# Shorter group statistics, a late identity and new instruction orders in a two-layer attention kernel

**Profiler page.** One profiled execution on the slowest core, in us unless ns is written; L12 is line 12 of the kernel. 1 busy time (PEld: TensorE's weight loads), 2 busy tenths in 40 slices (PEclk: granted clock), 3 DMA queues, 4 the chain that ended last, 5 costly groups with the idle time before them and its releaser, 6 DMA issues.

```text
span 56.2 us, 1230 instructions; the slowest of 8 cores (55.2 to 56.2 us)
## 1 busy us (share of the span) xinstructions
PE 51.4 (91%) x479; PEld 38.4 (68%) x479; DVE 38.0 (68%) x104; ACT 30.5 (54%) x60; POOL 5.2 (9%) x14
## 2 busy tenths in 40 slices
PE   2999969989999999999999999999999999999720
PEld 1677647769767588987868888684766677677500
DVE  0561485799999892977259974995979792337740
ACT  2622086153785229629774718974299478586100
POOL 3890372000000000000000000000000000000000
PEclk9999999999999999999999999999999999999999
DMA  0468100000000000000000000000000000001111
GB/s 0 106 91 173 38 0 0 0 0 0 0 12 0 0 0 0 0 0 6 0 0 0 12 0 6 0 0 0 12 0 0 0 0 0 0 1 34 23 23 23
DMA packets 1246, 0.79 MB, mean 14 GB/s; under 512 B 662, under 2 KB 1240, under 8 KB 1240
## 3 DMA queue, kind: packets, MB, share of 16 engines
q1 hardware_dynamic: 1240, 0.70, 6.4%
HBM read 0.57 MB, written 0.13 MB: 13 GB/s over the span
## 4 chain that ended last, share of the span: by engine, by line
PE 85%; DVE 6%; ACT 2%; issue 1%; DVEq 0%
PE o_ps L350 39%; PE pair_b L350 13%; PE pair_a L350 12%; PE pair_c L350 12%; PE t_ps L350 8%; DVE neg_max L350 2%; DVE g_st L350 2%; ACT g_st L350 1%; DVE x_st L350 1%; DVE w_st L350 1%; ACT pack_w L350 1%; ACT o_sb L350 0%; DVE out_sb L350 0%; DVE rec L350 0%; DVEq L167 0%
## 5 line engine op out<-in xcount | busy, mean ns | idle before, releaser
L350 PE MATMUL o_ps<-probs,val 128*64 128x128 f32 x128 | 8.8, 279 | 0.0
L350 PE MATMUL o_ps<-const-bfloat16-1.0 128*128 128x256 bf16 x33 | 7.4, 370 | 1.1 <-PEq L941 1.1
L350 PE MATMUL o_ps<-probs,xv 128*64 128x128 f32 x128 | 8.4, 278 | 0.0
L350 PEld LDWEIGHTS o_ps<-probs,xv 128*64 128x64 f32 x128 | 6.8, 136 | 1.8 <-issue 1.5
L350 DVE TENSOR_REDUCE neg_max<-pair_b 128x1 fp32r<-128x1024 f32 (+1 forms) x6 | 7.3, 1220 | 1.0 <-PE pair_b L350 0.9
L350 ACT ACTIVATE probs<-pair_c 128x1024 f32<-128x1024 f32 x7 | 7.2, 1025 | 1.2 <-PE pair_c L350 1.0
L350 PEld LDWEIGHTS o_ps<-probs,val 128*64 128x64 f32 x128 | 6.8, 136 | 1.4 <-issue 1.0
L350 ACT COPY o_sb<-o_ps 128x128 f32<-128x128 f32 x11 | 2.9, 266 | 8.8 <-PE o_ps L350 8.8
L350 ACT ACTIVATE probs<-pair_a 128x1024 f32<-128x1024 f32 x6 | 6.2, 1025 | 1.3 <-PE pair_a L350 1.1
L350 PEld LDWEIGHTS o_ps<-const-bfloat16-1.0 128*128 128x128 bf16 x33 | 4.4, 138 | 2.6 <-issue 1.1
L350 DVE TENSOR_REDUCE neg_max<-pair_a 128x1 fp32r<-128x1024 f32 (+1 forms) x4 | 4.9, 1220 | 0.3 <-PE pair_a L350 0.3
(11 more groups left out here) (119 smaller groups left out, 85.7 us busy)
## 6 DMA issues: line engine op xcount, KB each, us to landing
pack_a<-pack_a_in SPq DMA_DIRECT2D x1, 129.0 KB, 3.7
xq<-xq_in SPq DMA_DIRECT2D x1, 128.0 KB, 2.1
out<-out_sb SPq DMA_DIRECT2D x4, 32.0 KB, 1.5
pack_t<-pack_t_in SPq DMA_DIRECT2D x1, 123.5 KB, 3.1
ident<-ident_in SPq DMA_DIRECT2D x1, 64.0 KB, 2.8
pack_w<-pack_w_in SPq DMA_DIRECT2D x1, 60.5 KB
pack_w<-pack_w_in SPq DMA_DIRECT2D x1, 53.6 KB
```

Of the source, the lines that this page charges most:

```text
L350: made = operation(*operands, **options)
```

**Timings so far.**

| | before |
|---|---|
| median of 3 runs | 57.87 us (57.56 to 57.92) |
| the profiled execution's own time | 57.77 us |
| its span, slowest core | 56.2 us (cores 55.2 to 56.2) |
| TensorE busy | 51.4 us, 91% |
| VectorE busy | 38.0 us, 68% |
| ScalarE busy | 30.5 us, 54% |
| GpSimd busy | 5.2 us, 9% |
| table of the averages, 129.0 KB, issue to landing | 3.7 us |
| identity, 64.0 KB, issue to landing | 2.8 us |

**Reference program.**

```python
def _L0_conv_ref(x, gamma, beta, wq, bq, wk, bk, wv, bv, wp, bp):     # x: (8, 32, 32, 32)
    scale = jnp.asarray(C, x.dtype) ** (-0.5)
    h = group_norm(x, gamma, beta)          # 8 groups, EPS = 0.001
    q, k, v = h @ wq + bq, h @ wk + bk, h @ wv + bv
    attn = jnp.einsum('bhwc,bHWc->bhwHW', q, k) * scale
    attn = softmax over the 1024 keys
    proj = jnp.einsum('bhwHW,bHWc->bhwc', attn, v) @ wp + bp
    return h + proj

def _L1_conv_ref(x, Wf, bf, Wg, bg, Wh, bh, gamma):
    q, k, v = x @ Wf + bf, x @ Wg + bg, x @ Wh + bh
    s = softmax(einsum('bnd,bmd->bnm', q, k))
    return gamma * einsum('bnm,bmc->bnc', s, v) + x
```

**Modification.**

- Statistics. A second matmul (E), of ones with a column of EPS/128, puts EPS into the sum of the averages ahead of N, and a third column carries the averaged negative mean. The variance is then one step (ve) from three columns, and the step that squared the mean (sq) is gone. The negative mean is made before N (ng).
- Keys' weights (uh) are scaled by rstd and gamma at once; their product G moves from VectorE to GpSimd.
- The strip table is sent as bf16, at half the size.
- The identity and the turning table are sent once the second part of the weights has landed.
- All four lists are new: 21 fillers ahead of N become 12, 1 and 9 behind N; spans and jobs start in another order; the later fillers (Z1, Z5) are gone.

```diff
-A_COLS, A_WIDTH = columns((("avg", P), ("strip", P), ("gamma", 1), ("beta", 1)))
+A_COLS, A_WIDTH = columns((("avg", P), ("gamma", 1), ("beta", 1), ("strip", P // 2)))
...
 PE_PLAN = (
-    "Z21:O N:A0 Z1:O R0:B0 R1:B1 R2:C0 R3:C1 H:A1 Z1:O P:T G1:A0 G0:C0 W:T Z1:O S0.1:B G3:C1 Z1:O S0.0:A G2:C0 "
-    "G4:C1 S2.1:B V1:T M0:A0 V0:O X0.1:A S1.1:B X0.0:C S1.0:A O0.1:O S2.0:B M1:T S3.0:C O0.0:O M2:T X1.1:A X1.0:B "
-    "S3.1:C T0:T O1.1:O O1.0:O X2.1:A K0:B T1:T X2.0:C M3:A0 Z1:O O2.1:O K1:B X3.0:C S4.0:A S5.0:B O2.0:O X3.1:C "
-    "T2:T O3.0:O O3.1:O M4:C0 K2:A T3:T M5:C1 X4.0:B S6.0:A X5.0:C Z5:O K3:B O4.0:O S8.0:A M6:C0 S7.0:B O5.0:O "
-    "M8:T X6.0:C S9.0:A T4:T Z1:O X8.0:B M7:T Z1:O S10.0:C O6.0:O X7.0:A S10.1:B T5:T M9:C0 O8.0:O X9.0:A M10:B0 "
-    "T6:T O7.0:O T8:T X10.1:C O9.0:O X10.0:A T7:T O10.1:O T9:T O10.0:O T10:T "
+    "Z12:O E:A0 Z1:O N:A0 Z9:O R1:A1 H:B0 P:T R2:B1 R3:C0 R0:C1 G2:B0 G1:B1 G0:C1 W:T S1.1:A S1.0:B V0:T S0.0:C "
+    "S0.1:A V1:O M1:T G3:B0 G4:B1 X1.1:A M0:T X1.0:C S3.0:B S2.0:A O1.1:O X0.0:C S2.1:B S3.1:A O1.0:O M2:T X0.1:C "
+    "T1:T X2.0:B O0.0:O O0.1:O X2.1:A T0:T O2.0:O M3:C0 K1:B K0:A X3.0:C S5.0:B S4.0:A O2.1:O X3.1:C T2:T O3.0:O "
+    "O3.1:O M4:T K2:B M5:A0 T3:T X4.0:C X5.0:B S6.0:A K3:C O4.0:O S7.0:B M6:C0 S8.0:A T4:T O5.0:O M7:T X6.0:C "
+    "S9.0:B T5:T X7.0:A M8:T S10.0:C O6.0:O S10.1:B M9:T X8.0:A O7.0:O X9.0:C T6:T M10:A0 O8.0:O T7:T X10.0:B "
+    "O9.0:O X10.1:C T8:T O10.0:O T9:T O10.1:O T10:T "
 ).split()
 ACT_ORDER = (
-    "h i r0 r1 t r3 p g1 g0 w g3 g2 g4 m0 v0 x0.1 x0.0 m1 o0 m2 x1.1 x1.0 o1 x2.1 k0 x2.0 m3 k1 x3.0 o2 x3.1 o3 "
-    "m4 k2 m5 x4.0 x5.0 k3 o4 m6 o5 a8 m8 x6.0 x8.0 m7 a7 o6 x7.0 m9 a9 o8 x9.0 m10 o7 x10.1 o9 x10.0 o10 "
+    "h i r1 t p r3 r0 g2 g1 g0 w v0 m1 g3 g4 x1.1 m0 x1.0 x0.0 o1 m2 x0.1 x2.0 o0 x2.1 m3 k1 k0 x3.0 o2 x3.1 o3 "
+    "m4 k2 m5 x4.0 x5.0 k3 o4 m6 o5 m7 x6.0 a7 a8 m8 x7.0 o6 a9 m9 x8.0 o7 x9.0 m10 o8 x10.0 o9 x10.1 o10 "
 ).split()
 DVE_ORDER = (
-    "wz bn ag msq lo sq ve nm r2 G uh ul t0 l1 l0 wl s0.1 l3 s0.0 l2 s2.1 l4 v1 s1.1 s1.0 s2.0 s3.0 s3.1 e0 f0 h0 "
-    "d0 y0 q0 e1 f1 h1 d1 q1 y1 s4.0 s5.0 e2 f2 n5 h2 d2 n4 y2 q2 e3 f3 h3 d3 s6.0 n6 q3 y3 s8.0 c8 s7.0 c7 i4 "
-    "s9.0 s10.0 c9 s10.1 n10 i5 i6 u8 e8 w8 u7 e7 w7 u9 e9 w9 e10 w10 "
+    "wz bn ag msq ng lo ve nm uh ul r2 t0 l2 l1 l0 wl s1.1 s1.0 s0.1 s0.0 l3 l4 v1 s3.0 s2.0 s2.1 s3.1 e1 f1 h1 "
+    "d1 y1 e0 f0 h0 d0 y0 q1 q0 s5.0 n5 s4.0 e2 f2 y2 h2 d2 n4 q2 e3 f3 h3 d3 s6.0 q3 n6 y3 s7.0 i4 c7 s8.0 i5 c8 "
+    "s9.0 c9 s10.0 s10.1 n10 i6 u7 e7 w7 u8 e8 w8 u9 e9 w9 e10 w10 "
 ).split()
 POOL_ORDER = (
-    "ones one half tok tok1 rstd pr turn one1 pad1 "
+    "no eps ones one half tok tok1 rstd G pr turn one1 pad1 "
 ).split()
...
+            sp.wait_ge(v_loaded, 16)
             sp.dma_start(ident[:, :], i_in).then_inc(i_loaded, 16)
             sp.dma_start(pack_t[:, :], t_in).then_inc(t_loaded, 16)
...
+                elif kind == "E":
+                    q.wait_ge(pool_done, pool_at("eps"))
+                    q.run(nc.tensor.matmul, bank(s)[:, 0:3], ones_f, eps_part[:, :],
+                          start=True, stop=False).then_inc(pe_done, 1)
                 elif kind == "N":
                     q.wait_ge(a_loaded, 16)
-                    q.wait_ge(dve_done, dve_at("msq"))
-                    q.run(nc.tensor.matmul, bank(s)[:, 0:2], avg, moments[:, :],
-                          start=True, stop=True).then_inc(pe_done, 1)
+                    q.wait_ge(dve_done, max(dve_at("msq"), dve_at("ng")))
+                    q.run(nc.tensor.matmul, bank(s)[:, 0:3], avg, moments[:, :],
+                          start=False, stop=True).then_inc(pe_done, 1)
...
-                elif s == "sq":
+                elif s == "ng":
+                    q.wait_ge(dve_done, dve_at("ag"))
+                    q.run(nc.vector.tensor_scalar, moments[:, 2:3], moments[:, 0:1], -1.0, None,
+                          ALU.mult).then_inc(dve_done, 1)
+                elif s == "nm":
                     q.wait_ge(a_loaded, 16)
                     q.wait_ge(pe_done, pe_at("N"))
-                    q.run(nc.vector.tensor_scalar, mean_sq[:, :], stats[:, 0:1], stats[:, 0:1], None,
+                    q.run(nc.vector.tensor_scalar, neg_mean[:, :], stats[:, 2:3], gamma, None,
                           ALU.mult).then_inc(dve_done, 1)
...
                 elif s == "ve":
-                    q.wait_ge(dve_done, dve_at("sq"))
-                    q.run(nc.vector.tensor_scalar, var_eps[:, :], stats[:, 1:2], mean_sq[:, 0:1], EPS,
-                          ALU.subtract, ALU.add).then_inc(dve_done, 1)
+                    q.wait_ge(pe_done, pe_at("N"))
+                    q.run(nc.vector.tensor_scalar, var_eps[:, :], stats[:, 0:1], stats[:, 2:3], stats[:, 1:2],
+                          ALU.mult, ALU.add).then_inc(dve_done, 1)
...
                 elif s == "uh":
                     q.wait_ge(pool_done, pool_at("rstd"))
                     q.wait_ge(pe_done, pe_at("H"))
                     q.run(nc.vector.tensor_scalar, w_st[:, 0:GCOLS], bank("H")[:, 0:GCOLS],
-                          g_scale[:, 0:1], None, ALU.mult).then_inc(dve_done, 1)
+                          rstd[:, 0:1], gamma, ALU.mult, ALU.mult).then_inc(dve_done, 1)
...
+                elif s == "G":
+                    q.wait_ge(a_loaded, 16)
+                    made = q.run(nc.gpsimd.tensor_tensor, g_scale[0:STACK, :], rstd[0:STACK, :], gamma[0:STACK, :], ALU.mult)
```

More of the change, by code:

```diff
@@ L187, in attention_layers @@
         bn_parts = sb("bn_parts", [P, 6])
-        moments = sb("moments", [P, 2])
-        mean_sq = sb("mean_sq", [P, 1])
+        moments = sb("moments", [P, 3])
+        eps_part = sb("eps_part", [P, 3])
         neg_mean = sb("neg_mean", [P, 1])
@@ L213, in attention_layers @@
         ones_bf = nc.const_aps.tensor(1.0, (P, 2 * P), BF16)
+        ones_f = nc.const_aps.tensor(1.0, (P, P), F32)
         x_loaded = sem("x_loaded")
@@ L228, in attention_layers @@
         avg = pack_a[:, A_COLS["avg"]]
-        strip = pack_a[:, A_COLS["strip"]]
+        strip = pack_a[:, A_COLS["strip"]].bitcast(BF16)
         gamma = pack_a[:, A_COLS["gamma"]]
@@ L310, in vacated @@
                 return ((act_done, act_at("p")),)
-            if kind == "N":
-                return ((dve_done, max(dve_at("sq"), dve_at("nm"), dve_at("ve"))),)
+            if kind in "NE":
+                return ((dve_done, max(dve_at("nm"), dve_at("ve"))),)
             if kind == "H":
@@ L328, in same_slot @@
         def same_slot(s, r):
-            return s[0] == r[0] == "X" and where(s) == where(r)
+            return s[0] == r[0] == "X" and where(s) == where(r) or (s, r) == ("E", "N")
         def last_turn_read(j):
@@ L414, in _ @@
                 elif kind == "g":
-                    q.wait_ge(dve_done, dve_at("G"))
+                    q.wait_ge(pool_done, pool_at("G"))
                     q.wait_ge(pe_done, pe_at(f"G{j}"))
@@ L678, in _ @@
                     q.wait_ge(dve_done, dve_at("bn"))
-                    q.run(nc.vector.bn_aggr, moments[:, :], bn_parts[:, :]).then_inc(dve_done, 1)
+                    q.run(nc.vector.bn_aggr, moments[:, 0:2], bn_parts[:, :]).then_inc(dve_done, 1)
                 elif s == "msq":
@@ L690, in _ @@
                           ALU.subtract).then_inc(dve_done, 1)
-                elif s == "sq":
-                    q.wait_ge(a_loaded, 16)
-                    q.wait_ge(pe_done, pe_at("N"))
-                    q.run(nc.vector.tensor_scalar, mean_sq[:, :], stats[:, 0:1], stats[:, 0:1], None,
+                elif s == "ng":
+                    q.wait_ge(dve_done, dve_at("ag"))
+                    q.run(nc.vector.tensor_scalar, moments[:, 2:3], moments[:, 0:1], -1.0, None,
                           ALU.mult).then_inc(dve_done, 1)
@@ L700, in _ @@
                     q.wait_ge(pe_done, pe_at("N"))
-                    q.run(nc.vector.tensor_scalar, neg_mean[:, :], stats[:, 0:1], gamma, -1.0,
-                          ALU.mult, ALU.mult).then_inc(dve_done, 1)
+                    q.run(nc.vector.tensor_scalar, neg_mean[:, :], stats[:, 2:3], gamma, None,
+                          ALU.mult).then_inc(dve_done, 1)
                 elif s == "ve":
-                    q.wait_ge(dve_done, dve_at("sq"))
-                    q.run(nc.vector.tensor_scalar, var_eps[:, :], stats[:, 1:2], mean_sq[:, 0:1], EPS,
-                          ALU.subtract, ALU.add).then_inc(dve_done, 1)
+                    q.wait_ge(pe_done, pe_at("N"))
+                    q.run(nc.vector.tensor_scalar, var_eps[:, :], stats[:, 0:1], stats[:, 2:3], stats[:, 1:2],
+                          ALU.mult, ALU.add).then_inc(dve_done, 1)
                 elif s == "t0":
@@ L712, in _ @@
                           ALU.mult).then_inc(dve_done, 1)
-                elif s == "G":
+                elif s == "uh":
                     q.wait_ge(pool_done, pool_at("rstd"))
[L716 to L721, removed]
```

(10 more changed lines are left out.)

**Effect.** Run time went up by 7.2%.

| | before | changed |
|---|---|---|
| median | 57.81 us (57.56 to 57.92, 4 runs) | 61.97 us (61.85 to 62.81, 4 runs) |
| ratio to before | | 1.0724, 95% interval 1.0698 to 1.0749 |
| profiled execution | 57.77 us | 62.01 us |
| span, slowest core | 56.2 us (cores 55.2 to 56.2) | 60.2 us (cores 55.7 to 60.2) |

The kernel became 7% slower.

A forecast was written before the change was run, and what follows sets the result against it. The prediction took a chain of small steps over four engines until about 9.7 us, then gapless TensorE work, as the bounds; 0.5 and 0.3 us, so 0.8 us off 57.87, gave 57.1 us, between 56.4 and 58.0.

The forecast's parts named there:

- The table alone gates the averaging matmul, some 0.5 us sooner: At the start: with twelve fillers ahead instead of 21, ending near 3.75 us, only the table holds back this matmul.
- The slow clock: TensorE idles before the statistics, nine fillers take 2.0 us, all behind about 1 us late: 58.3 us; slower by over 1%: 0.11.
- The squared mean and the keys' scale, 0.54 us off the way to the scaled weights: At the start: squared mean removed, 0.26 us with handover, and keys' scale moved off the way, 0.28 us with handovers.
- kept 0.2 us: For the first scores: 0.2 us of about 1.1 us on paper, given nine fillers, five ScalarE copies and a wider first block.
- The first maxima come 0.4 to 0.6 us sooner: After the first scores: two reductions of 1.22 us follow each other without the 0.49 us correction between them.
- Five fillers of 0.67 us go, 0.3 us of all is kept: In TensorE's full stretch: eight fillers go, five of them 0.67 us; 0.3 us counted, as part of their wait stays.
- The extra averaging matmul lies in idle time; the late identity is harmless: At the start the added matmul falls in idle time; the identity, sent later, is wanted only near 13.7 us.

**Why the prediction was wrong.**

The main cause of the 4.2 us is the level of TensorE's clock. The step that failed is the one that cut the fillers ahead of the averaging matmul: the forecast booked it as a gain of 0.5 us, and priced its danger, a clock that stays low, at 1 us. Where it came true the low clock held until 13 to 15.5 us, and the core that ended last took 4.0 us more of span than the slowest before (60.2 against 56.2). The change left thirteen fillers (twelve, the matmul of ones, one) ahead of the averaging matmul where 21 had stood, so on half of the cores of the profiled execution TensorE ran dry at 4.3 us and idled 0.58 to 0.80 us until the table had landed. Those cores stayed at 1.2 GHz all that while, and the time is that of the slowest core: 59.6 to 60.2 us of span against 55.7 to 56.5 us on the cores of the same execution that hadn't idled. Moving nine fillers behind that matmul in the otherwise unchanged kernel before cost 2.8 us by itself in the two lower of four runs (57.79 to 60.19 and 60.94) and 3.3 us by their median (61.11); adding eight fillers ahead in the changed kernel gave back 2.8 us (61.97 to 59.17).

Point by point:

- **"The table alone gates the averaging matmul, some 0.5 us sooner": the timing held, the reading of it failed.** It came at 4.13 to 4.25 us on four cores and 4.85 to 5.07 us on four, against 5.53 us on five of eight before and 4.95 to 5.44 us on three. The table gated it on the four late cores alone. On the others the table was in by 3.6 us, and what stood ahead was the fillers, which ended near 4.3 us and not near 3.75, since the sum left out the matmul of ones and the filler behind it. The 5.18 us for the landing was one core's: before, the cast that needs the table began at 3.70 to 3.79 us on five cores. The table shrank from 129.0 to 97.0 KB, a quarter and not a third. Above all, the 21 fillers weren't a delay to be saved. They carried TensorE to the rise of its clock, which before came between about 4.4 and 6.8 us, depending on the core, and on five of the eight only after the 21 had ended.
- **The slow clock, priced as nine fillers at 2.0 instead of 1.0 us, about 1 us, and given a chance of 0.11 with all other losses: right mechanism, wrong size, wrong chance.** The nine took 2.08 us against 1.17 us, as said. Everything behind them was slow too: from the averaging matmul to the first scores 8.08 us on core 3 and 5.22 us on core 0 (5.07 to 13.15, 4.13 to 9.35), 2.86 us more. With 0.94 us for the later table and 0.70 us behind the first scores, that makes the 4.5 us between their spans. The forecast of 58.3 us for this way stopped counting at the ninth filler. And with a microsecond of idling forecast, and eight cores of which the slowest counts, the chance of 0.11 was too low for what the forecast itself assumed.
- **"The squared mean and the keys' scale, 0.54 us off the way to the scaled weights": true there, and worth nothing.** With the old orders and the new arithmetic the kernel took 57.87 us against 57.79, ratio 1.0013 (0.9998 to 1.0029). The scaled weights started 0.28 us earlier on core 0, but the product waited for ScalarE's copy of the projected weights, which ended at 7.29 and 7.30 us. The forecast had named ScalarE's copies and still kept 0.2 us.
- **"The first maxima come 0.4 to 0.6 us sooner": offset.** With eight of the nine fillers put ahead, one core ran 4.27 us from the averaging matmul to the first scores (5.08 to 9.35), against 3.72 us with the old orders (5.01 to 8.73): the new start, with its wide first block, took 0.55 us longer. The second reduction then came 1.14 us behind the first (10.11, 11.25) instead of 1.78 us (9.49, 11.27), so from the averaging matmul it started 0.09 us sooner (6.17 against 6.26 us). To the end of the span it is 50.6 against 50.2 us, so by these two cores the new orders are some 0.4 us slower at an equal clock; where these arise wasn't located. The kernel closest to such a comparison, with the spreading matmuls together, took 58.28 us, ratio 1.0099 (1.0073 to 1.0125).
- **"Five fillers of 0.67 us go, 0.3 us of all is kept": nothing was kept.** The transposes behind them go to a bank that an exponential of 1.02 us still reads, in both kernels; before, the fillers ran during that wait, and now TensorE stands idle in it. TensorE on core 0 of the changed kernel, then the timeline of core 0 of the kernel before:

```profile
35.85 0.63 PE L351 MATMUL pair_c<-ident,tok_st 128*128 128x128 f32 x4 [0.75 <-ACT probs L351]
```

```profile
34.86 0.73 PE L350 MATMUL o_ps<-const-bfloat16-1.0 128*128 128x256 bf16 x5
...
35.60 0.63 PE L350 MATMUL pair_b<-ident,tok_st 128*128 128x128 f32 x4
```

  These five fillers were a wait with another name. The three other fillers of the full stretch weren't looked at singly; with the whole way 0.4 us longer, nothing of theirs shows either.
- **"The extra averaging matmul lies in idle time; the late identity is harmless": half held.** The identity never was what TensorE waited for. The extra matmul is free only where the table is late; with 21 fillers ahead it moved the averaging matmul from 5.53 to 5.77 us on the cores that rise late.

Of the 4.2 us the runs place 2.8 in the idle stretch, by closing it with the rest kept. Of the other 1.4 us (59.17 against 57.8), 0.4 goes when the nine fillers behind become four (58.76), and 0.5 more with one filler and the spreading matmuls together (58.28). The last 0.5 is the new orders with, at most, 0.1 of the arithmetic. These steps are differences of single kernels, the last two measured on another chip; taken in another order they could come out differently.

Still open is what decides for each core when its clock rises. With 21 fillers ahead but thin work behind them (three columns, one filler, one matmul pair on 32 rows), ten of 72 core spans were 58.8 or 58.9 us and seven of nine runs above 60.3 us; with three more fillers there, or four pairs side by side, none of 32 each, though on another chip; four pairs side by side in the old orders had none of 80 on the same chip. So the rise can be missed without idling ahead of the averaging matmul, and one core rose in spite of an idle 0.30 us. Which share of idling and of thin work matters wasn't separated further.

**What to carry to other kernels.**

Before fillers ahead of a wait are cut or moved behind it, read on every core when equal matmuls change their duration, and keep dense work up to the latest of these times; the price of a miss is everything until the next rise, not the fillers. On eight cores the slowest counts: a miss of one core in seven decides most runs. A step taken off a chain pays only if no other engine's step ends at the same place; here the wait in brackets of the product matmul named ScalarE before and after.

**What the hardware showed that was not expected.**

- The column of the granted clock reads 1.00 in stretches where matmuls run at the 1.2 GHz level (nine fillers in 2.08 us) as well as at 2.4 GHz (1.17 us). The level has to be read from durations.
- In the profiled execution of the changed kernel four cores rose between about 4.3 and 6 us, by their nine fillers; those that missed it stayed low until 13 to 15.5 us (core 3 past 15 us, though its TensorE was busy for 7.70 of 7.70 us from 5.3 to 13.0 us). In the kernel before with its fillers moved, it ended between 9 and 13 us.
- The same 97 KB table, issued at 1.50 us on each core, was in on four cores by 3.48 to 3.59 us, when ScalarE's cast of it starts, and on the four others only at 4.74 to 4.95 us, in the same execution. In the kernel before, with 129 KB, the cast starts at 3.70 to 3.79 us on five cores and at 4.82 to 5.18 us on three.
